# Scaling the first attention's probabilities on GpSimd instead of ScalarE, with the engines' orders rewritten

## The chip, the cores and the metric

One Trainium2 chip, all 8 of its cores, one launch. Each core takes one batch element of the input (128 rows of 512 features) and runs the whole program on it; the weights are read from HBM by every core. The time is device microseconds (us) of the slowest core; the median of three runs counts.

## What is computed

Four layers, each an attention-like block and a feed-forward block, with a layer norm ahead of each and the block's result added to `x`:

```
x = x + autocorrelation(layernorm(x), ctx)            # "L0", by Fourier matrices
x = x + linear with weights quantized to 8 bits       # "L0" ffn
x = x + attention(layernorm(x), ctx)                  # "L1": 32 heads, 8 key/value heads, softmax
x = x + linear + gated low-rank experts               # "L1" ffn
x = x + group attention                               # "L2"
x = x + per-head gelu MLP on permuted features        # "L2" ffn
x = x + causal attention(layernorm(x), ctx), rotary   # "L3": 32 heads, 8 key/value heads
x = x + w3' (silu(w1' x) * (w2' x))                   # "L3" ffn, w' = NF4 rounding of w in blocks of 64
```

In an attention the scores of a head are turned to probabilities by `exp(score - max)`, divided by their sum over the keys. That division is what the change moves.

## The kernel before

The program is written engine by engine: each engine has one queue, executed in order, and the engines meet by semaphores. Two kinds of work share the queues.

**The chain** is the model itself, from the first norm to the last block. Its two large parts are the attentions L1 ("the first attention" below) and L3 ("the second"). Each goes through 8 groups of 4 heads. In a group TensorE makes queries from a 1 MB block of weights, then scores; VectorE takes their negated maximum (`negmax`, L1043); ScalarE takes the exponentials with their sums (L844); VectorE inverts the sums (`recip`, L1058); ScalarE multiplies each of the four heads' probabilities by its inverted sum (L861, four instructions of 128x128); TensorE transposes them, ScalarE copies that out (L856), TensorE makes the heads' outputs, ScalarE copies these out (L867, L869), TensorE multiplies by the output weights into a bank that collects all groups. At the end VectorE adds this bank to `x` (L1064). In the second attention VectorE also rotates queries (L1052 to L1054) and keys (`krot`, L1079 to L1081), and GpSimd adds their halves (L496 and L490).

**The decoding** is work on weights alone: the NF4 rounding of w1, w2, w3. It goes through 17 tiles (128x1024; two of them 128x704) and has to be done by the last block, so it lies beside everything else. For a tile VectorE takes the blocks' maxima (L1197 to L1201), GpSimd scales the tile (L503), ScalarE takes 11 sign functions (L923, L940), VectorE adds ten of them up (L1216, one "step" each), while GpSimd makes four further levels by steep slopes, clips and adds (L532, L541, L546). VectorE adds GpSimd's part (L1220) and multiplies by the blocks' maxima (L1227); TensorE transposes the result and ScalarE copies it out (L950, L956).

How both are interleaved is written out: a table for each engine (`SYNC_ORDER` to `GPSIMD_ORDER`) says how many instructions or short runs of which thread come next. In them `c` is the chain, `s` the decoding's steps, `p` the first signs, `n` GpSimd's scaling of tiles, `k` keys and values, `t` the transposes of decoded weights, and `q`, `o`, `i`, `l` are loads.

```
yield slot(3.5)
act.wait_ge(b_recip, G + 1)
for h in range(GROUP):
    i = act.activation(prob[:, G % 2, h], prob[:, G % 2, h], ACT.Copy, scale=recip[:, h:h + 1])
i.then_inc(b_prob, 1)
```

Of the kernel before, what the change touches and what calls it, by code (L numbers as in the profile page):

```python
# [16 lines left out]
ALU = mybir.AluOpType  # L17
# [4 lines left out]
P = 128  # L22
# [3 lines left out]
N_KV = 8  # L26
GROUP = 4
# [154 lines left out]
def turned_before(n):  # L182
# [6 lines left out]
    "i12 k3 i1 q3 o2 i1 k5 i2 q1 k1 l2 q1 l1 q1 l2 i1 l2 i1 k1 l1 q1 k1 l1 o1 l2 q1 o1 l4 o1 l3 q1 l3 o1 l1 o1 k1 l4 q1 l2 o2 l1 k4 q1 o1 k1 q3 o2 q2 o2 q1 "  # L189
    "o3 "  # L190
)
TENSOR_ORDER = (
    "c3 w2 k2 c2 w1 c1 k2 c2 k1 c1 k1 c1 k1 c1 t1 c1 k1 t1 c2 k1 c1 t1 c4 t1 c1 t1 c3 t1 c7 t1 c3 t1 c2 k1 c3 t1 c7 t1 c3 t1 c1 k1 c1 t1 c3 k1 c1 t1 c1 k1 "
    "c1 t1 c4 k1 t1 c1 t1 c1 k1 c2 k1 t1 c2 t1 k1 c2 t1 c3 t1 c11 t1 c10 t1 c4 t1 c3 t1 c2 t1 c2 t3 c2 t1 c1 t1 c1 t2 c2 t2 c1 "
)
SCALAR_ORDER = (
# [5 lines left out]
)  # L202
VECTOR_ORDER = (
# [3 lines left out]
)  # L207
GPSIMD_ORDER = (
    "c1 n2 s9 n1 s6 c2 s3 c2 s2 n1 s4 c1 s9 n1 s9 n1 s11 n1 s13 n1 s12 n1 s5 k2 s1 c1 s5 n1 s1 c1 k1 s5 c2 s1 k1 c1 s2 c1 n1 s1 k1 s8 k1 s2 c1 n1 s1 k1 s3 "
    "c1 k1 s5 c1 n1 s2 c1 s8 c1 s2 n1 s3 c1 s3 k1 s3 c1 s2 n1 s3 c1 s2 c1 s9 n1 s9 n1 c1 s5 n1 s19 "  # L210
# [3 lines left out]
def program(nc, w, out):  # L214
    with ExitStack() as stack:
# [241 lines left out]
        def _(pool):  # L457
# [26 lines left out]

            def rotated_keys():
                yield
                for g in range(N_KV):
                    yield
                    pool.wait_ge(k_rot, g + 1)
                    pool.tensor_tensor(kT[1][:, g], krot[:, 0], krot[:, 1], ALU.add).then_inc(b_kT, 1)  # L490
# [67 lines left out]
            in_turn(GPSIMD_ORDER, c=in_order(norms(), chain(), rotations()), k=rotated_keys(), n=scaled(), s=rises())  # L558
# [247 lines left out]
        def _(act):  # L806
# [27 lines left out]
            def attention(layer):  # L834
                for g in range(-1, N_KV + 1):
# [21 lines left out]
                    if 0 <= g < N_KV:  # L857
                        yield slot(3.5)
                        act.wait_ge(b_recip, G + 1)
                        for h in range(GROUP):  # L860
                            i = act.activation(prob[:, G % 2, h], prob[:, G % 2, h], ACT.Copy, scale=recip[:, h:h + 1])  # L861
                        i.then_inc(b_prob, 1)
# [107 lines left out]
        def _(dve):  # L970
# [65 lines left out]
            def attention(layer):  # L1036
                for g in range(-1, N_KV):
# [271 lines left out]
```

## Time and profile before

| | |
|---|---|
| runs of the kernel | 411.17, 411.80, 412.25 us; median 411.8 |
| the profiled execution | 413.23 us; span of its slowest core (core 1) 411.4 us |
| spans of the eight cores | 404.6 to 411.4 us |
| busy share: TensorE, VectorE, ScalarE, GpSimd | 81, 85, 73, 77 % |
| first attention, first `negmax` to its sum into `x` | 68.35 to 173.94 us |
| second attention, its norm to its sum into `x` | 243.62 to 360.32 us |
| last block, from there to the end | 360.32 to 411.4 us |

The span runs from the first to the last instruction of a core; the run's time holds a little more. An engine's busy share is an average over stages with different limits; waits are named by the engine that waits and by the instruction that ended the wait.

### The profile page before, as it was taken

How to read it: one execution, taken by the hardware profiler on the slowest of the kernel's cores; microseconds unless marked ns; L12 is line 12 of the kernel's file. 1: busy time of each engine (PE TensorE's matmuls, PEld its weight loads, DVE VectorE, ACT ScalarE, POOL GpSimd, SP SyncE). 2: the span in 40 equal slices, each digit the busy share in tenths (PEclk: the TensorE clock that was granted, in tenths of full speed). 3: DMA queues.
4: the chain of work that ended last, by engine and by line, in shares of the span. 5: the costliest groups of instructions: out<-in, count | busy, mean ns of one | idle time of the engine just before them, and what ended most of it. 6: DMA issues, size and time to landing. Idle time of an engine off the chain costs nothing.

```text
span 411.4 us, 5387 instructions; the slowest of 8 cores (404.6 to 411.4 us)
## 1 busy us (share of the span) xinstructions
PE 331.3 (81%) x1696; PEld 248.4 (60%) x1696; DVE 350.5 (85%) x473; ACT 299.7 (73%) x531; POOL 314.9 (77%) x248
## 2 busy tenths in 40 slices
PE   0768788787989998976617968787889998969996
PEld 0364578664768763543417847774676663359984
DVE  3289999999797789997889999999999998899882
ACT  1338559999899999944544868597889978886850
POOL 1928879998979998988543987699898459987970
PEclk9959899997888888867757778989978887767888
DMA  7992438997387574031110553334743434000000
GB/s 205 276 345 101 152 95 225 267 291 254 123 229 264 153 246 180 11 104 51 51 51 2 172 187 124 133 131 143 273 153 123 170 126 172 9 2 2 0 0 27
DMA packets 16796, 57.82 MB, mean 141 GB/s; under 512 B 4992, under 2 KB 6528, under 8 KB 12416
## 3 DMA queue, kind: packets, MB, share of 16 engines
q1 hardware_dynamic: 14320, 48.89, 36.7%
q10 hardware_dynamic: 2448, 8.59, 6.4%
q8 instruction: 14, 0.23, 0.3%
q14 instruction: 14, 0.11, 0.1%
HBM read 57.21 MB, written 0.26 MB: 140 GB/s over the span
## 4 chain that ended last, share of the span: by engine, by line
DVE 23%; PE 23%; ACT 10%; issue 8%; POOL 7%; DMA 3%; DVEq 1%; ACTq 0%; POOLq 0%; SPq 0%
PE ps L563 21%; DVE ps L1216 11%; ACT sign L923 5%; DMA o_ring<-in_o 3%; POOL pooled L546 3%; DVE u L1227 2%; DVE ps L1220 2%; PE ps L572 1%; DVE absmax L1197 1%; POOL slope L541 1%; POOL slope L532 1%; DVE rot_b L1054 1%; DVE rot_b L1053 1%; DVE xn L982 1%; ACT prob L844 1%
## 5 line engine op out<-in xcount | busy, mean ns | idle before, releaser
L1216 DVE SCALAR_TENSOR_TENSOR ps<-sign,ps 128x1024 f32<-128x1024 bf16 (+1 forms) x170 | 201.9, 1187 | 18.2 <-ACT sign L923 5.0
L923 ACT ACTIVATE sign<-v,shift 128x1024 bf16<-128x1024 f32 (+1 forms) x170 | 183.5, 1124 | 11.6 <-DVE ps L1216 8.4
L546 POOL TENSOR_TENSOR pooled<-pooled,slope 128x1024 f32<-128x1024 f32 (+1 forms) x51 | 116.2, 2278 | 3.2
L532 POOL TENSOR_SCALAR slope<-v 128x1024 f32<-128x1024 f32 (+1 forms) x68 | 69.8, 1026 | 6.3 <-POOL pooled L546 1.8
L563 PE MATMUL ps<-o_ring,oT 128*128 128x512 f32 x128 | 70.1, 699 | 2.0 <-DMA o_ring<-in_o 1.3
L563 PE MATMUL ps<-xnT,q_ring 128*128 128x128 f32 x512 | 68.8, 300 | 0.7 <-ACT xnT L816 0.7
L563 PEld LDWEIGHTS ps<-xnT,q_ring 128*128 128x128 f32 x512 | 67.5, 217 | 1.0 <-ACT xnT L816 1.0
L503 POOL TENSOR_TENSOR v<-v,inv 128x1024 f32<-128x1024 f32 (+1 forms) x17 | 31.6, 1857 | 37.5 <-DVE inv L1201 37.5
L541 POOL TENSOR_SCALAR slope<-slope 128x1024 f32<-128x1024 f32 (+1 forms) x51 | 51.7, 1013 | 3.0
L563 PEld LDWEIGHTS ps<-o_ring,oT 128*128 128x128 f32 x128 | 27.0, 222 | 32.5 <-issue 30.7
L563 PEld LDWEIGHTS ps<-ctxT,kv_ring 128*128 128x128 f32 x128 | 19.4, 227 | 13.4 <-issue 13.3
L563 PE MATMUL ps<-ctxT,kv_ring 128*128 128x128 f32 x128 | 20.8, 316 | 7.9 <-ACT w12T L880 6.1
L563 PE MATMUL ps<-xnT,w12T 128*128 128x128 f32 x176 | 26.4, 326 | 0.7 <-ACT xnT L816 0.7
L844 ACT ACTIVATE prob<-ps,negmax 128x128 f32<-128x128 f32 x64 | 22.7, 373 | 5.7 <-DVE negmax L1043 5.7
L563 PEld LDWEIGHTS ps<-xnT,w12T 128*128 128x128 f32 x176 | 26.0, 241 | 1.0 <-ACT xnT L816 1.0
L940 ACT ACTIVATE ps<-v,shift 128x1024 f32<-128x1024 f32 (+1 forms) x17 | 18.6, 1094 | 9.8 <-DVE u L1227 8.6
L861 ACT ACTIVATE prob<-prob,recip 128x128 f32<-128x128 f32 x64 | 20.7, 408 | 6.1 <-DVE recip L1058 4.4
L1220 DVE TENSOR_TENSOR ps<-ps,pooled 128x1024 f32<-128x1024 f32 (+1 forms) x17 | 20.3, 1193 | 2.6 <-DVE ps L1216 0.9
L1197 DVE TENSOR_REDUCE absmax<-v 128x16 f32<-128x1024 f32 (+1 forms) x17 | 20.0, 1176 | 1.4 <-DVE region L1227 0.4
L563 PE MATMUL ps<-kv_ring,ctxT 128*128 128x128 f32 x128 | 20.3, 312 | 0.0
L496 POOL TENSOR_TENSOR qT<-rot_a,rot_b 128x512 f32<-128x512 f32 x8 | 10.2, 1270 | 11.9 <-DVE rot_b L1054 11.8
L563 PEld LDWEIGHTS ps<-kv_ring,ctxT 128*128 128x128 f32 x128 | 19.1, 228 | 0.0
(178 smaller groups left out, 489.1 us busy)
## 6 DMA issues: line engine op xcount, KB each, us to landing
q_ring<-in_q SPq DMA_DIRECT2D x16, 1024.0 KB, 8.1
o_ring<-in_o SPq DMA_DIRECT2D x16, 1024.0 KB, 8.2
kv_ring<-in_kv SPq DMA_DIRECT2D x16, 512.0 KB, 5.2
v<-in_gates ACTq DMA_DIRECT2D x11, 512.0 KB, 6.6
v<-in_downs ACTq DMA_DIRECT2D x4, 512.0 KB, 5.6
region<-in_w SPq DMA_DIRECT2D x1, 1024.0 KB, 9.0
region<-in_wb SPq DMA_DIRECT2D x1, 1024.0 KB, 7.4
v<-in_downs ACTq DMA_DIRECT2D x2, 352.0 KB, 4.5
```

The costliest lines, as they stand in the source:

```text
L503: pool.tensor_tensor(blocks(tile_v(n)), blocks(tile_v(n)), across(inv, n), ALU.mult).then_inc(s_scaled, 1)
L532: pool.tensor_scalar(tile_slope(n, j % 2), v_n, factor * STEEP, -at * STEEP, ALU.mult, ALU.add).then_inc(s_pool_step, 1)
L541: pool.tensor_scalar(t if j else sum_n, t, low + rise, low, ALU.min, ALU.max).then_inc(s_pool_step, 1)
L546: pool.tensor_tensor(sum_n, sum_n, tile_slope(n, j % 2), ALU.add).then_inc(s_pooled if j == levels - 1 else s_pool_step, 1)
L563: return pe.matmul(o, l, r, start=first, stop=last)
L844: i = act.activation(prob[:, G % 2, h], scores(G)[:, chunk(h)], ACT.Exp, bias=negmax[:, h:h + 1], accum_out=sums[:, h:h + 1])
L861: i = act.activation(prob[:, G % 2, h], prob[:, G % 2, h], ACT.Copy, scale=recip[:, h:h + 1])
L923: act.activation(tile_sign(n, k), tile_v(n), ACT.Sign, bias=shift[:, SIGNED[k + 1]:SIGNED[k + 1] + 1], scale=shifts[SIGNED[k + 1]][0]).the ...
L940: act.activation(tile_sum(n), tile_v(n), ACT.Sign, bias=shift[:, k:k + 1], scale=shifts[k][0]).then_inc(s_first, 1)
L1197: dve.tensor_reduce(a, blocks(tile_v(n)), AX.X, ALU.max, apply_absolute_value=True)
L1216: dve.scalar_tensor_tensor(tile_sum(n), tile_sign(n, k), half_rise(SIGNED[k + 1]), tile_sum(n), ALU.mult, ALU.add).then_inc(s_step, 1)
L1220: dve.tensor_tensor(tile_sum(n), tile_sum(n), pooled_part(n), ALU.add).then_inc(s_added_pool, 1)
```

## The change

In the first attention GpSimd multiplies a group's four heads in one instruction (128x512), the inverted sums broadcast along the keys. ScalarE's four instructions stay in the second attention alone. VectorE's inversion of the next group's sums, which overwrites `recip`, now waits for that product. And all five tables are written anew.

```
+            def probabilities():
+                for g in range(N_KV):
+                    yield group_slot(0, g, 3.5)
+                    pool.wait_ge(b_recip, g + 1)
+                    pool.tensor_tensor(prob[:, g % 2], prob[:, g % 2], recip[:].unsqueeze(2).broadcast_to([P, GROUP, P]), ALU.mult).then_inc(b_prob, 1)
...
-            in_turn(GPSIMD_ORDER, c=in_order(norms(), chain(), rotations()), k=rotated_keys(), n=scaled(), s=rises())
+            in_turn(GPSIMD_ORDER, c=in_order(norms(), chain(), probabilities(), rotations()), k=rotated_keys(), n=scaled(), s=rises())
...
-                    if 0 <= g < N_KV:
+                    if layer == 1 and 0 <= g < N_KV:
                         yield slot(3.5)
                         act.wait_ge(b_recip, G + 1)
...
                         dve.wait_ge(b_exp, G + 1)
+                        if G:
+                            dve.wait_ge(b_prob, G)
                         dve.reciprocal(recip[:], sums[:]).then_inc(b_recip, 1)
...
-    "c1 n2 s9 n1 s6 c2 s3 c2 s2 n1 s4 c1 s9 n1 s9 n1 s11 n1 s13 n1 s12 n1 s5 k2 s1 c1 s5 n1 s1 c1 k1 s5 c2 s1 k1 c1 s2 c1 n1 s1 k1 s8 k1 s2 c1 n1 s1 k1 s3 "
+    "c1 n2 s11 n1 s5 c2 s5 c3 s1 n1 s9 n1 s2 c1 s5 c1 s6 n1 s1 c1 s5 c1 s5 n1 s7 c1 s3 n1 s1 c1 s8 c1 s3 n1 s3 k2 s1 c1 s6 k1 s2 n1 s5 c2 k1 s4 n1 s9 c2 k1 "
```

What the rewritten tables move, counted in the two orders of VectorE: how many of the 170 steps (L1216), of the 17 additions of GpSimd's part (L1220), codings (L1227) and maxima (L1197), and of the 8 key rotations (L1079) stand ahead of a point of the chain.

| ahead of | before: steps, additions, codings, maxima, rotations | changed |
|---|---|---|
| third norm (ahead of the first attention) | 10, 0, 0, 2, 0 | 10, 1, 1, 3, 0 |
| first `negmax` of the first attention | 16, 1, 1, 3, 0 | 18, 1, 1, 3, 0 |
| first attention's sum into `x` | 67, 6, 6, 8, 1 | 78, 7, 7, 9, 3 |
| seventh norm (ahead of the second attention) | 90, 9, 9, 11, 5 | 101, 10, 10, 12, 7 |
| first `negmax` of the second attention | 100, 9, 9, 11, 7 | 105, 10, 10, 12, 7 |
| second attention's sum into `x` | 146, 14, 14, 16, 8 | 151, 15, 15, 17, 8 |

GpSimd, from its addition to `x` behind the third norm to its part of the fourth norm: 6 scalings, 24 slopes, 24 clips, 18 adds, 1 key addition before; 7, 27, 27, 19 and 2 now, and the 8 products.

GpSimd, in the midst of the first attention, about one tile; before:

```order
L541 TENSOR_SCALAR pooled<-slope 128x1024
L541 TENSOR_SCALAR slope<-slope 128x1024
L532 TENSOR_SCALAR slope<-v 128x1024
L546 TENSOR_TENSOR pooled<-pooled,slope 128x1024
L541 TENSOR_SCALAR slope<-slope 128x1024
L532 TENSOR_SCALAR slope<-v 128x1024
L503 TENSOR_TENSOR v<-v,inv 128x1024
L546 TENSOR_TENSOR pooled<-pooled,slope 128x1024
```

and now (L489 is the product, L509, L538, L547 and L552 are the lines that were L503, L532, L541 and L546):

```order
L509 TENSOR_TENSOR v<-v,inv 128x1024
L552 TENSOR_TENSOR pooled<-pooled,slope 128x1024
L489 TENSOR_TENSOR prob<-prob,recip 128x512
L538 TENSOR_SCALAR slope<-v 128x1024 x2
L547 TENSOR_SCALAR pooled<-slope 128x1024
L547 TENSOR_SCALAR slope<-slope 128x1024
L538 TENSOR_SCALAR slope<-v 128x1024
L489 TENSOR_TENSOR prob<-prob,recip 128x512
L552 TENSOR_TENSOR pooled<-pooled,slope 128x1024
```

The products stand between the decoding's instructions, here the third behind a scaling and an add, and the fourth behind five more.

VectorE, from the norm ahead of the second attention to its first `negmax`; before:

```order
L982 TENSOR_SCALAR xn<-x,mean_var,rstd 128x512
L1216 SCALAR_TENSOR_TENSOR ps<-sign,ps 128x1024 x3
L1079 TENSOR_TENSOR krot<-ps,cosk 128x128
L1080 TENSOR_TENSOR krot<-ps,sink 64x128
L1081 TENSOR_TENSOR krot<-ps,sink 64x128
L1216 SCALAR_TENSOR_TENSOR ps<-sign,ps 128x1024 x2
L1052 TENSOR_TENSOR rot_a<-ps,cosT 128x512
L1053 TENSOR_TENSOR rot_b<-ps,sinT 64x512
L1054 TENSOR_TENSOR rot_b<-ps,sinT 64x512
L1079 TENSOR_TENSOR krot<-ps,cosk 128x128
L1080 TENSOR_TENSOR krot<-ps,sink 64x128
L1081 TENSOR_TENSOR krot<-ps,sink 64x128
```

(then five more steps and the `negmax`), and now:

```order
L988 TENSOR_SCALAR xn<-x,mean_var,rstd 128x512
L1224 SCALAR_TENSOR_TENSOR ps<-sign,ps 128x1024 x3
L1058 TENSOR_TENSOR rot_a<-ps,cosT 128x512
L1059 TENSOR_TENSOR rot_b<-ps,sinT 64x512
L1060 TENSOR_TENSOR rot_b<-ps,sinT 64x512
L1224 SCALAR_TENSOR_TENSOR ps<-sign,ps 128x1024
L1049 TENSOR_REDUCE negmax<-ps 128x4
```

Six steps and two key rotations have left this stretch; they stand earlier now.

TensorE, the end of its queue (L776 transposes decoded weights, `region<-o_ring` are L563's products of the last matrix); before:

```order
L776 MATMUL ps<-ident,region 128x128 x4
L563 MATMUL ps<-region,o_ring 128x256 x15
L776 MATMUL ps<-ident,region 128x128 x6
L776 MATMUL ps<-ident,region 96x128
L563 MATMUL ps<-region,o_ring 128x256 x7
```

and now:

```order
L782 MATMUL ps<-ident,region 128x128 x4
L569 MATMUL ps<-region,o_ring 128x256 x11
L782 MATMUL ps<-ident,region 128x128 x6
L782 MATMUL ps<-ident,region 96x128
L569 MATMUL ps<-region,o_ring 128x256 x11
```

The last transposes now stand four products earlier, ahead of products that can be made while their copies run.

## Rows read from the trace of the kernel before

**Rows 1.** Busy share by engine: busy us, share of the span, instructions

```profile
PE 331.3 (81%) x1696; PEld 248.4 (60%) x1696; DVE 350.5 (85%) x473; ACT 299.7 (73%) x531; POOL 314.9 (77%) x248
```

**Rows 2.** Stages: busy us of PE, PEld, DVE, ACT, POOL; granted clock, DMA

```profile
68.35:173.94 105.59, 95.33 (x480) 67.85 (x479) 91.16 (x99) 100.29 (x211) 95.93 (x70) 0.84 0.65 204
240.22:360.32 120.10, 102.04 (x519) 74.21 (x519) 112.05 (x138) 99.64 (x189) 96.46 (x75) 0.84 0.39 138
360.32:411.40 51.08, 43.65 (x257) 39.51 (x255) 39.05 (x42) 30.28 (x38) 33.29 (x28) 0.77 0.02 6
```

**Rows 3.** ScalarE's four products a group, in the first attention: count, busy us, mean ns

```profile
L861 ACT ACTIVATE prob<-prob,recip 128x128 f32<-128x128 f32 x32 | 10.5, 425 | 0.6 <-ACT sign L923 0.4 <-DVE recip L1058 0.2
```

**Rows 4.** VectorE's waits in the first attention: us in total, times, longest

```profile
DVE ps L1216 <- ACT sign L923: 5.0, 6, 2.0
DVE recip L1058 <- ACT prob L844: 1.6, 1, 1.6
DVE ps L1216 <- ACT ps L940: 1.4, 2, 0.9
```

**Rows 5.** GpSimd's waits from 57.86 to 174.5 us

```profile
POOL v L503 <- DVE inv L1201: 5.7, 5, 2.4
POOL slope L532 <- POOL pooled L546: 0.8, 5, 0.2
```

**Rows 6.** VectorE in order of time: start, us, instruction; decoding without a wait

```profile
56.27 1.23 DVE L1220 TENSOR_TENSOR ps<-ps,pooled 128x1024 f32<-128x1024 f32 x1
...
58.84 1.22 DVE L1197 TENSOR_REDUCE absmax<-v 128x16 f32<-128x1024 f32 x1
...
60.56 7.88 DVE L1216 SCALAR_TENSOR_TENSOR ps<-sign,ps 128x1024 f32<-128x1024 bf16 x6
68.35 0.69 DVE L1043 TENSOR_REDUCE negmax<-ps 128x4 f32<-128x512 f32 x1
...
165.04 0.28 DVE L1079 TENSOR_TENSOR krot<-ps,cosk 128x128 f32<-128x128 f32 x1
...
165.95 7.89 DVE L1216 SCALAR_TENSOR_TENSOR ps<-sign,ps 128x1024 f32<-128x1024 bf16 x6
```

**Rows 7.** GpSimd in order of time: add, clip, slope, add

```profile
76.18 2.36 POOL L546 TENSOR_TENSOR pooled<-pooled,slope 128x1024 f32<-128x1024 f32 x1
78.62 1.07 POOL L541 TENSOR_SCALAR slope<-slope 128x1024 f32<-128x1024 f32 x1
79.77 1.04 POOL L532 TENSOR_SCALAR slope<-v 128x1024 f32<-128x1024 f32 x1
80.89 2.37 POOL L546 TENSOR_TENSOR pooled<-pooled,slope 128x1024 f32<-128x1024 f32 x1
```

**Rows 8.** GpSimd's instructions by shape: count, busy us, mean ns, idle before

```profile
L503 POOL TENSOR_TENSOR v<-v,inv 128x1024 f32<-128x1024 f32 x15 | 28.8, 1922 | 34.5 <-DVE inv L1201 34.5
L496 POOL TENSOR_TENSOR qT<-rot_a,rot_b 128x512 f32<-128x512 f32 x8 | 10.2, 1270 | 11.9 <-DVE rot_b L1054 11.8
L490 POOL TENSOR_TENSOR kT<-krot 128x128 f32<-128x128 f32 x8 | 3.7, 457 | 2.0 <-DVE krot L1081 1.8
L503 POOL TENSOR_TENSOR v<-v,inv 128x704 f32<-128x704 f32 x2 | 2.7, 1366 | 3.0 <-DVE inv L1201 3.0
```

**Rows 9.** GpSimd at the fourth norm, behind the first attention

```profile
175.80 0.22 POOL L465 TENSOR_SCALAR var<-mean_var 128x1 f32<-128x1 f32 x1 [1.34 <-DVE mean_var L979]
```

**Rows 10.** TensorE in order of time: the second attention's first scores

```profile
255.51 1.05 PE L563 MATMUL ps<-kT,qT 128*128 128x128 f32 x8
```

**Rows 11.** VectorE: the second attention's first `negmax`

```profile
260.77 0.68 DVE L1043 TENSOR_REDUCE negmax<-ps 128x4 f32<-128x512 f32 x1
```

**Rows 12.** VectorE: the last tile is coded

```profile
402.02 0.89 DVE L1227 SCALAR_TENSOR_TENSOR region<-ps,absmax 128x704 f32<-128x704 f32 x1
```

**Rows 13.** TensorE at the end: the last transposes and products

```profile
403.01 1.11 PE L776 MATMUL ps<-ident,region 128*128 128x128 f32 x7 [0.28 <-issue]
404.82 3.97 PE L563 MATMUL ps<-region,o_ring 128*128 128x256 f32 x14 [0.69 <-ACT region L956]
```

More of the change, by code:

```diff
@@ L188 @@
 SYNC_ORDER = (
-    "i12 k3 i1 q3 o2 i1 k5 i2 q1 k1 l2 q1 l1 q1 l2 i1 l2 i1 k1 l1 q1 k1 l1 o1 l2 q1 o1 l4 o1 l3 q1 l3 o1 l1 o1 k1 l4 q1 l2 o2 l1 k4 q1 o1 k1 q3 o2 q2 o2 q1 "
-    "o3 "
+    "i14 k2 i1 k1 q2 o2 k1 q1 k2 o1 k1 i1 k1 l3 k1 l2 q1 k1 q1 l1 i1 l1 q1 l1 k1 l1 i1 l2 o1 l3 q1 l1 q1 l1 k1 o2 l5 q1 o1 l8 o1 k1 o1 k1 o2 k1 q2 k2 q4 o1 "
+    "q1 o1 q1 o4 "
 )
 TENSOR_ORDER = (
-    "c3 w2 k2 c2 w1 c1 k2 c2 k1 c1 k1 c1 k1 c1 t1 c1 k1 t1 c2 k1 c1 t1 c4 t1 c1 t1 c3 t1 c7 t1 c3 t1 c2 k1 c3 t1 c7 t1 c3 t1 c1 k1 c1 t1 c3 k1 c1 t1 c1 k1 "
-    "c1 t1 c4 k1 t1 c1 t1 c1 k1 c2 k1 t1 c2 t1 k1 c2 t1 c3 t1 c11 t1 c10 t1 c4 t1 c3 t1 c2 t1 c2 t3 c2 t1 c1 t1 c1 t2 c2 t2 c1 "
+    "c3 k2 c1 w2 c1 w1 c1 k2 c2 k1 t1 k1 t1 c2 k1 c1 k1 t1 c1 k1 c1 t1 c2 k1 c2 t1 c5 t1 c5 t1 c3 t1 c4 t1 c1 t1 c8 t1 k1 c1 t1 c2 k1 c3 t2 c1 k1 c5 k1 t1 "
+    "c3 k1 t1 c1 t1 c1 k1 c1 t1 c3 t1 k1 t1 c5 t1 c3 t1 c24 t1 c2 t1 c1 t1 c3 t1 c1 t2 c1 t1 c1 t1 c2 t2 c1 t2 c2 "
 )
 SCALAR_ORDER = (
[5 rows of a table removed]
[5 rows of a table added]
 )
 VECTOR_ORDER = (
[3 rows of a table removed]
[3 rows of a table added]
 )
 GPSIMD_ORDER = (
-    "c1 n2 s9 n1 s6 c2 s3 c2 s2 n1 s4 c1 s9 n1 s9 n1 s11 n1 s13 n1 s12 n1 s5 k2 s1 c1 s5 n1 s1 c1 k1 s5 c2 s1 k1 c1 s2 c1 n1 s1 k1 s8 k1 s2 c1 n1 s1 k1 s3 "
-    "c1 k1 s5 c1 n1 s2 c1 s8 c1 s2 n1 s3 c1 s3 k1 s3 c1 s2 n1 s3 c1 s2 c1 s9 n1 s9 n1 c1 s5 n1 s19 "
+    "c1 n2 s11 n1 s5 c2 s5 c3 s1 n1 s9 n1 s2 c1 s5 c1 s6 n1 s1 c1 s5 c1 s5 n1 s7 c1 s3 n1 s1 c1 s8 c1 s3 n1 s3 k2 s1 c1 s6 k1 s2 n1 s5 c2 k1 s4 n1 s9 c2 k1 "
+    "s1 c1 s1 k1 c1 n1 s7 k1 s2 c1 s2 n1 s1 c1 s2 c1 s6 c1 s4 n1 s2 c1 s2 k1 s5 c1 s1 n1 s2 c1 s5 k1 s2 n1 c1 s9 c1 s2 n1 s9 c1 s4 n1 s12 "
 )
```

16 rows, old and new, of tables (SCALAR_ORDER, VECTOR_ORDER) are left out of this document.

## The prediction

> **What bounds the kernel now.** I read the busy shares first, then the stages, then who waits in the stage that the change touches. Over the whole span VectorE is the busiest engine, 350.5 of 411.4 us [rows 1]: the reader should see that the decoding, not TensorE, fills the program. The stages tell more [rows 2]. In the first attention, 105.6 us long, ScalarE is busy for 100.3 us, GpSimd for 95.9, TensorE for 95.3 and VectorE for 91.2: all four are nearly full. In the second attention VectorE is busy for 112.1 of 120.1 us. In the last block, 51.1 us long, it is TensorE that leads, with 43.7 us at a granted clock of 0.77. So what the change saves on ScalarE is wanted only in the first attention, and every engine that it could hand the room to is nearly full there.
>
> **What the change takes away.** ScalarE's 32 products of the first attention are busy for 10.5 us, 425 ns each [rows 3]. That frees ScalarE, not the end: what it is worth is what VectorE lost to ScalarE. In this stage VectorE waited 5.0 us for signs, 1.4 us for first signs and 1.6 us for the exponentials' sums [rows 4], in all 8.0 us. More than 8.0 us can't come from there.
>
> **What the new tables put into the same stage: VectorE.** This is the largest part of the change, larger than the product. By the count of the tables VectorE now does, between the first `negmax` and the attention's sum into `x`, 60 steps instead of 51, 6 additions, codings and maxima instead of 5 each, and 3 key rotations instead of 1. Durations are taken from start to start, where nothing waits [rows 6]: six steps go from 60.56 to 68.35, 1.30 us each; an addition and a coding from 56.27 to 58.84, 2.57; a maximum with its inverse from 58.84 to 60.56, 1.72; a key rotation from 165.04 to 165.95, 0.91. So 9 x 1.30 + 2.57 + 1.72 + 2 x 0.91 = 17.8 us more in a queue with at most 8.0 us to give: this stage grows by 9.8 to 17.8 us by VectorE. It also starts later: ahead of the third norm stand an addition, a coding and a maximum more, 2.57 + 1.72 = 4.3 us, and by the first `negmax` two steps more, 2.6 us. VectorE had no gap of note there, so both count.
>
> **GpSimd.** Its waits in this stage are 5.7 + 0.8 = 6.5 us [rows 5]. It gets one scaling, three slopes, three clips and one add more, which is part of a further tile, one key addition, and the 8 products. Start to start an add takes 2.44 us, a clip 1.15, a slope 1.12 [rows 7]; a scaling takes 1.92, a key addition 0.46 [rows 8]. That is 1.92 + 3 x 1.12 + 3 x 1.15 + 2.44 + 0.46 = 11.6 us. No row shows the product itself. The nearest is the scaling, which too has an operand broadcast along the row: 1366 ns at 704 columns and 1922 at 1024 [rows 8], so 1.74 ns a column, and 1.03 us at 512; with the 0.08 us that an add shows from its end to the next start, 1.11 us. Its bounds are the 128x128 addition below, 0.46 + 0.08 = 0.54, and the plain 128x512 addition above, 1.27 + 0.08 = 1.35 us [rows 8]. I take 1.11, as it is the same kind of operand: 8 x 1.11 = 8.9 us, with 4.3 and 10.8 as its ends. Together 20.5 us more, of which 6.5 at most fall into former waits: GpSimd needs 14.0 to 20.5 us more between its additions behind the third and its part of the fourth norm. The fourth norm's root stands behind all of it in GpSimd's queue, so it can't come sooner. Before, GpSimd was there 1.34 us early [rows 9]. The start is 4.3 us later, so the fourth norm is later by 4.3 + 14.0 - 1.3 = 17.0 us, even if GpSimd never waits. VectorE's floor for the same point is 2.6 + 9.8 = 12.4 us; the later of the two holds, GpSimd's. The added wait of VectorE's inversion for the product of the group before has behind it all of VectorE's queue; by the tables a tile's worth of steps stands between the two, so I cost it at nothing, and price it as a rival.
>
> At this point a rule of the Trainium skill speaks against the row. Its page "Perfetto Trace Analysis", section "Optimization Strategy", says to find the gaps of the most contended engine within a regime and to make what ends them finish sooner; that is what freeing ScalarE does. By this rule alone the stage would shrink by the 8.0 us of gaps and the kernel would take about 404 us; by the queues the next stage starts 17.0 later. The trace can't settle it, for it has no stage with the room left free.
>
> **Between the attentions** both orders hold the same decoding (23 steps, 3 of each of the rest, 4 rotations): nothing.
>
> **Entry of the second attention.** Six steps and two rotations less stand ahead of the first `negmax`, 6 x 1.30 + 2 x 0.91 = 9.6 us. Only a part is gained, for then the chain is late next: the first scores end at 255.51 + 1.05 = 256.6 us [rows 10], the `negmax` began at 260.77 [rows 11]. So 4.2 us are gained, and VectorE waits for the rest. From there to the sum into `x` both orders hold the same 46 steps: nothing.
>
> **The last block** has 5 steps, an addition, a coding and a short maximum less on VectorE, some 10.4 us (the short maximum taken as 1.35). But here TensorE is dense. Before, VectorE's last coding ended at 402.91 [rows 12] and TensorE came to the transposes that wait for it at 403.01 with 0.28 us idle [rows 13]: both were ready together. Take VectorE's part away and TensorE stays. What is gained is the 0.28, the 0.69 us for the copy of the last transposes [rows 13], now covered by four products, and four transposes fewer, 0.6 by the seven that take 1.11 [rows 13]: 1.5 us.
>
> **The sum**: 17.0 - 4.2 - 1.5 = 11.3 us more. The profiled execution took 413.23 us, 1.4 above the median of 411.8, so I add to the median: 423.1 us. With the product at its lower bound it is 4.6 less, 418.5, which is also where VectorE's floor alone leads (12.4 - 4.2 - 1.5 = 6.7); if GpSimd keeps its 6.5 us of waits it is 429.6. So the forecast's own range is 418 to 430.
>
> **The rivals.**
> *Faster, the last block gives all of it back.* The 10.4 us taken from the last block shorten it in full, GpSimd's products cost little, and VectorE loses its 8.0 us of gaps: 12.4 - 4.2 - 10.4 = -2.2, so 409.6 us. The place is TensorE's queue in the last block; it decides when TensorE gets through in 51.1 - 10.4 = 40.7 us. At the clock of 0.77 its 43.7 us of work don't fit; at the full 2.4 GHz they would be 33.6 us, and with the 7.4 us in which it waits 41.0: just so. For it: the stage is longer than VectorE's work there. Against: no late stage here was granted more than 0.84 [rows 2]. Chance 0.08. Beyond it lies the gain of all 8.0 us of gaps with nothing in their place, 403.8 us: VectorE's and GpSimd's added work would have to hide in waits that no row shows. Chance 0.02. The rule of the Trainium skill above ("Perfetto Trace Analysis", "Optimization Strategy") is on the side of this last case.
> *No change.* As before, with a clock of about 0.9 in the last block: 43.7 x 0.77 / 0.9 = 37.3 us, which saves 6.4 and the 1.5: 12.4 - 4.2 - 7.9 = 0.3, so 412.1 us. Chance 0.07.
> *Slower still, a new wait.* The product stands behind a scaling and an add in GpSimd's queue (1.92 + 2.44 = 4.4 us); where it is late, the transposes, the exponentials two groups on and VectorE's next inversion wait, and with it the steps behind it. Two or three groups of eight at 4.4 us are 9 to 13 us on top: about 434 us. For it: GpSimd's queue is full. Against: two buffers of probabilities. Chance 0.12.
> The forecast keeps 0.71.
>
> **How the numbers follow.** About 0.3%, 1.2 us, is what a measurement of this kernel can tell from no change. Faster: the first rival with the gain beyond it, 0.08 + 0.02 = 0.10. Same: the second, 0.07. Slower: the forecast and the third, 0.83. The range of 412 to 430 us holds the forecast's own and about half of the second rival; it leaves out the first, the third and the tails, 0.2.
>
> **What would show it.** In the changed profile: GpSimd over 95% busy in the first attention, and that stage 115 us or longer; a product of 1.0 to 1.1 us; the first attention's sum into `x` at 187 us or later; a wait of VectorE of some 5 us for queries or scores behind the seventh norm; the last block 49 to 50 us long, with VectorE idle in it for over 15 us. Wrong if the first attention takes no more than 110 us, or if the last block falls below 45 us. If the inversions (now L1066) wait for GpSimd by more than 3 us in all, the third rival is at work.

## The result and the profile after

The changed kernel took 423.71 us (median of 4 runs, 421.31 to 427.25), the kernel before 411.49 us (median of 4, 410.24 to 412.25): a ratio of 1.029, 95% interval 1.025 to 1.032, so 12.2 us slower. The longest of the four runs fell in a slower state (a lower granted clock on some cores); the ratio, and the medians and ratios of the experiments below, leave such runs out, and without it the changed kernel's median is 423.1 us. The profiled execution took 423.1 us, its slowest core (core 3) 421.0 us, the other seven 415.6 to 418.3.

Where the time went is clearer on the median of the eight cores than on the slowest one, for core 3 lost time of its own (below). Each row is the start of a VectorE instruction (the last one the end of the last addition to `x`), median of the eight cores in each trace:

| point of the chain | before | changed | later by | forecast |
|---|---|---|---|---|
| third norm | 55.5 | 59.25 | 3.75 | 4.3 |
| first `negmax` of the first attention | 68.0 | 70.1 | 2.0 | 2.6 |
| fourth norm | 175.35 | 192.35 | 17.0 | 17.0 |
| norm ahead of the second attention | 241.6 | 258.25 | 16.65 | 17.0 |
| its first `negmax` | 259.3 | 272.8 | 13.55 | 12.8 |
| second attention's sum into `x` | 357.7 | 372.85 | 15.15 | 12.8 |
| end | 406.25 | 415.25 | 9.0 | 11.3 |

The busy shares of the slowest core:

```profile
PE 323.9 (77%) x1696; PEld 243.0 (58%) x1696; DVE 356.2 (85%) x473; ACT 290.3 (69%) x499; POOL 320.3 (76%) x256
```

Against [rows 1] they say next to nothing. The stages do (columns as in [rows 2]: length, then busy time of PE, PEld, DVE, ACT, POOL, the granted clock, DMA). First attention, second attention and last block, on the slowest core:

```profile
70.75:193.72 122.97, 107.36 (x514) 79.11 (x513) 111.01 (x119) 104.97 (x195) 114.44 (x85) 0.77 0.56 179
259.44:376.74 117.30, 93.55 (x491) 69.11 (x491) 104.17 (x124) 89.98 (x179) 92.06 (x71) 0.90 0.36 123
376.74:421.00 44.26, 36.87 (x253) 33.47 (x253) 29.31 (x32) 23.24 (x31) 21.13 (x19) 0.92 0.02 7
```

and the first attention on core 1, which stands for the seven others (116.76 to 116.81 us on all of them):

```profile
69.50:186.26 116.76, 93.22 (x514) 68.26 (x512) 107.53 (x118) 104.32 (x194) 111.84 (x83) 0.91 0.60 191
```

Set beside [rows 2]: the first attention grew from 105.6 us (104.5 on the median core) to 116.8; ScalarE, which the change was to free, does 104 us of work there instead of 100, since the tables gave it more signs (L929, 61 on core 1 instead of 50) than the product took away. GpSimd rose from 95.9 to 111.8. The last block shrank from 51.1 to 44.3.

The product costs what was estimated, 1.07 us (columns: count, busy us, mean ns, idle before):

```profile
L489 POOL TENSOR_TENSOR prob<-prob,recip 128x512 f32<-128x512 f32 x8 | 8.5, 1067 | 3.2 <-DVE recip L1066 3.2
```

GpSimd's waits in the first attention, on core 1, are one line where [rows 5] had 6.5 us (us in total, times, longest):

```profile
POOL slope L538 <- POOL pooled L552: 0.6, 4, 0.2
```

From 59.27 to 191.74 us its queue has hardly another gap: on the median core GpSimd's work from its addition behind the third norm to its part of the fourth grew from 110.1 to 129.3 us, 19.2 us where the prediction had 20.5, and its waits shrank from 6.9 to 1.0 us. Its instructions on the way, on core 1: the first product, which VectorE's inversion had released 10.6 us earlier (72.56 + 0.17), and its part of the fourth norm:

```profile
83.36 1.05 POOL L489 TENSOR_TENSOR prob<-prob,recip 128x512 f32<-128x512 f32 x1
...
190.81 0.22 POOL L465 TENSOR_SCALAR var<-mean_var 128x1 f32<-128x1 f32 x1 [0.17 <-issue]
191.17 0.57 POOL L467 TENSOR_TENSOR rstd<-var,power 128x1 f32<-128x1 f32 x1
```

In [rows 9] GpSimd came to that norm 1.34 us early and waited for VectorE's mean; now VectorE waits for GpSimd's root. VectorE on core 1, at the fourth norm, and at the entry of the second attention:

```profile
72.56 0.17 DVE L1066 RECIPROCAL recip<-sums 128x4 f32<-128x4 f32 x1
...
191.78 0.55 DVE L988 TENSOR_SCALAR xn<-x,mean_var,rstd 128x512 f32<-128x512 f32 x1 [2.59 <-POOL rstd L467]
...
266.72 0.69 DVE L1058 TENSOR_TENSOR rot_a<-ps,cosT 128x512 f32<-128x512 f32 x1 [4.24 <-PE ps L569]
...
271.54 0.69 DVE L1049 TENSOR_REDUCE negmax<-ps 128x4 f32<-128x512 f32 x1 [1.47 <-PE ps L569]
```

The last two rows answer to [rows 10, 11]: 4.24 + 1.47 = 5.7 us of waits for queries and scores, the "some 5 us" that the prediction named. No inversion waits for GpSimd in the first attention (VectorE's waits there are 0.9 us for exponentials and 0.8 us for first signs), so the third rival was not at work by its own sign. TensorE does wait in this stage for ScalarE's copies of the transposed probabilities. Before and now, core 1:

```profile
PE ps L563 <- ACT probT L856: 1.6, 2, 1.0
...
PE ps L569 <- ACT probT L862: 13.2, 7, 5.4
```

With the product back on ScalarE (run 1 below, core 0) that wait is 15.3 us, so it came with the tables and not with the product.

The end of TensorE's queue on core 1, which answers to [rows 13]:

```profile
402.28 0.63 PE L782 MATMUL ps<-ident,region 128*128 128x128 f32 x4 [0.74 <-ACT region L962]
402.74 4.92 PE L569 MATMUL ps<-region,o_ring 128*128 128x256 f32 x22
407.86 0.96 PE L782 MATMUL ps<-ident,region 128*128 128x128 f32 x7 [0.20 <-issue]
408.65 4.92 PE L569 MATMUL ps<-region,o_ring 128*128 128x256 f32 x22
```

The 0.69 us in front of the last products are gone, as said, and 22 products take 4.92 us, 224 ns each, where 14 took 3.97, 284 ns each: the clock, 1.00 there against 0.81 before.

Core 3 lost 6.2 us more in its first attention. TensorE there, in order of time:

```profile
122.97 5.83 PE L569 MATMUL ps<-xnT,q_ring 128*128 128x128 f32 x32 [1.99 <-DMA q_ring<-in_q]
```

A block of queries came 2 us late; from there on the steps, the inversions and GpSimd's queue slipped one behind the other, by 2 us at first and 6 us at the attention's end. Some of it comes back: VectorE's wait for GpSimd's root is short here, so the fourth norm is 125.8 us behind the first `negmax` on this core and 122.3 on the others, 3.5 us more.

### The profile page after: what moved, and what is told of

Read it like the earlier page. It is cut to its first block and busy times, and to the rows that moved or that the text cites. A ratio compares the mean times of both kernels' runs of the same rounds, so it can differ in the third digit from the quotient of the medians.

```text
span 421.0 us, 5378 instructions; the slowest of 8 cores (415.6 to 421.0 us)
## 1 busy us (share of the span) xinstructions
PE 323.9 (77%) x1696; PEld 243.0 (58%) x1696; DVE 356.2 (85%) x473; ACT 290.3 (69%) x499; POOL 320.3 (76%) x256
## 5 line engine op out<-in xcount | busy, mean ns | idle before, releaser
L929 ACT ACTIVATE sign<-v,shift 128x1024 bf16<-128x1024 f32 (+1 forms) x170 | 183.4, 1122 | 14.1 <-DVE ps L1224 10.5
L552 POOL TENSOR_TENSOR pooled<-pooled,slope 128x1024 f32<-128x1024 f32 (+1 forms) x51 | 116.1, 2276 | 2.7
L569 PE MATMUL ps<-xnT,q_ring 128*128 128x128 f32 x512 | 73.0, 312 | 3.3 <-DMA q_ring<-in_q 2.0
L569 PEld LDWEIGHTS ps<-xnT,q_ring 128*128 128x128 f32 x512 | 71.7, 228 | 4.3 <-DMA q_ring<-in_q 2.3
L538 POOL TENSOR_SCALAR slope<-v 128x1024 f32<-128x1024 f32 (+1 forms) x68 | 69.0, 1014 | 6.5 <-POOL pooled L552 2.1
L569 PE MATMUL ps<-o_ring,oT 128*128 128x512 f32 x128 | 64.1, 648 | 1.0 <-ACT oT L873 0.8
L547 POOL TENSOR_SCALAR slope<-slope 128x1024 f32<-128x1024 f32 (+1 forms) x51 | 51.4, 1008 | 3.0
L509 POOL TENSOR_TENSOR v<-v,inv 128x1024 f32<-128x1024 f32 (+1 forms) x17 | 31.2, 1837 | 18.9 <-DVE inv L1209 18.8
L569 PEld LDWEIGHTS ps<-o_ring,oT 128*128 128x128 f32 x128 | 25.2, 208 | 28.3 <-issue 26.0
L569 PE MATMUL ps<-ctxT,kv_ring 128*128 128x128 f32 x128 | 21.7, 325 | 9.5 <-issue 7.2
L569 PE MATMUL ps<-xnT,w12T 128*128 128x128 f32 x176 | 21.8, 288 | 1.0 <-DVE o_ring L1241 0.7
L569 PEld LDWEIGHTS ps<-xnT,w12T 128*128 128x128 f32 x176 | 21.3, 203 | 1.6 <-issue 0.9
L578 PE MATMUL ps<-ident,u 128*128 128x128 f32 x88 | 15.3, 304 | 8.5 <-DVE u L1235 4.1
L465 POOL TENSOR_SCALAR var<-mean_var 128x1 f32<-128x1 f32 x8 | 2.9, 356 | 24.9 <-DVE mean_var L985 24.5
L956 ACT COPY w12T<-ps 128x512 f32<-128x512 f32 x22 | 12.9, 588 | 12.3 <-PE ps L578 12.3
```

What stands on the lines that cost most here:

```text
L509: pool.tensor_tensor(blocks(tile_v(n)), blocks(tile_v(n)), across(inv, n), ALU.mult).then_inc(s_scaled, 1)
L538: pool.tensor_scalar(tile_slope(n, j % 2), v_n, factor * STEEP, -at * STEEP, ALU.mult, ALU.add).then_inc(s_pool_step, 1)
L547: pool.tensor_scalar(t if j else sum_n, t, low + rise, low, ALU.min, ALU.max).then_inc(s_pool_step, 1)
L552: pool.tensor_tensor(sum_n, sum_n, tile_slope(n, j % 2), ALU.add).then_inc(s_pooled if j == levels - 1 else s_pool_step, 1)
L569: return pe.matmul(o, l, r, start=first, stop=last)
L578: i = pe.transpose(o[:, chunk(c)], src(c), ident[:])
```

## The experiments

Each kernel was profiled and timed beside the kernel before on the same chip. Where one core is quoted, it is named; the clock differs from core to core and from run to run, so lengths of a stage are compared at equal clock.

**1. The tables alone.** The changed kernel, with the product back on ScalarE:

```
-                    if layer == 1 and 0 <= g < N_KV:
+                    if 0 <= g < N_KV:
...
-            in_turn(GPSIMD_ORDER, c=in_order(norms(), chain(), probabilities(), rotations()), ...
+            in_turn(GPSIMD_ORDER, c=in_order(norms(), chain(), rotations()), ...
```

and eight `c` more in `SCALAR_ORDER`, eight fewer in `GPSIMD_ORDER`.

> All five new tables stay, but the product goes back to ScalarE (eight places in its queue, where GpSimd did it); GpSimd's eight products are gone. Theory A (the decoding that the tables pull into the first attention is the cost; the product adds little): GpSimd falls from full to some 93% there, VectorE keeps its 111 us of work and ScalarE gets 10 us onto 107, so the stage stays at 114 to 120 us and the kernel at 419 to 427 us. Theory B (the product on GpSimd is the cost: its work, or its lateness in the chain): the stage falls back to 104 to 108 us and the kernel to 411 to 415 us.

426.55 us, ratio to before 1.037 (1.030 to 1.043). The first attention took 121.3 to 123.0 us, longer than theory A had it; core 0:

```profile
71.80:193.10 121.30, 90.93 (x517) 67.26 (x516) 107.90 (x118) 114.05 (x227) 108.12 (x78) 0.94 0.57 183
```

Theory B falls, and A holds but for the stage's size: the loss is in the tables. Under these tables the product on GpSimd even helps (116.8 against 121.3 us). That fits the 10 us that it takes from ScalarE, which is at 114 of 121 us here; other places for the eight products in ScalarE's order were not tried.

**2. The product alone.** The kernel before, with the product on GpSimd: the changed kernel's `probabilities()` and VectorE's wait, and in the old tables eight `c` moved from ScalarE's to GpSimd's, each to the first place behind its inversion.

> The tables of the kernel before, with the product on GpSimd: eight places put into its queue right behind the inversions, eight taken from ScalarE's. Theory A: GpSimd's 8.5 us fit in part into its 6.5 us of waits and VectorE loses some of its 5.0 us of waits for signs, so the first attention takes 102 to 108 us (105.6 before) and the kernel 408 to 414 us. Theory B: each product is late behind instructions of up to 2.4 us, the first attention grows by 8 us or more and the kernel takes 417 us or more.

415.88 us, ratio 1.010 (1.007 to 1.014); the first attention took 107.3 to 108.7 us (before 103.2 to 105.6). Core 2, the stage, and in its waits the two that are new in size:

```profile
66.00:173.40 107.40, 84.62 (x481) 61.07 (x480) 93.31 (x99) 90.09 (x178) 102.68 (x78) 0.95 0.63 201
```

```profile
PE ps L579 <- POOL prob L490: 13.3, 4, 6.9
...
DVE ps L1225 <- ACT sign L930: 5.6, 3, 4.1
```

Neither theory's numbers were met. The room that ScalarE gets (90 us busy instead of 100) brings nothing: GpSimd's queue has no wait left but 0.6 us, TensorE waits 13.3 us for products and VectorE still waits 5.6 us for signs, one of them 4.1.

**3. Half of it.** As 2, for groups 2 to 5 alone (`POOL_GROUPS = (2, 3, 4, 5)`), where VectorE had waited for signs.

> As the product alone, but for groups 2 to 5 alone, where VectorE waited for signs; the other four groups stay on ScalarE. Theory A: 4.3 us of products fit into GpSimd's 6.5 us of waits, VectorE's 5.0 us of waits for signs shrink to 2 or less: 408 to 411 us, so faster than before by 0 to 3 us. Theory B: half of the loss of all eight groups, 414 us or more.

412.88 us, ratio 1.002 (0.9995 to 1.005): no difference, and no gain either. Four products fit into GpSimd's waits, but on core 2 VectorE's waits for signs shrank only from 4.7 to 3.7 us. Freeing ScalarE was worth nothing in either dose, with the products at these places.

**4. The fourth norm earlier in GpSimd's queue.**

```
-    ... s2 n1 s5 c2 k1 s4 n1 s9 c2 k1 "
+    ... s2 n1 s3 c1 s2 c1 k1 s4 n1 s9 "
```

> The changed kernel with GpSimd's part of the fourth norm two instructions (2.2 us) earlier in its queue. If GpSimd's queue alone sets the fourth norm (VectorE waited 2.6 us for its root there on seven of the cores), the norm and all behind it come 2.2 us earlier: 421 to 422 us. If something else sets what follows (VectorE's decoding, the chain on TensorE), nothing is gained: 423 to 424 us.

The norm came 2.2 us earlier (3.3 instead of 5.5 us behind the sum into `x`, on core 1), but the kernel took 427.06 us, ratio 1.035 (1.030 to 1.040), above both ranges: nothing was gained. Of the 2.2 us 0.4 are left at the norm ahead of the second attention (both counted from the first `negmax`, core 1). VectorE, core 1, two instructions that now run beside GpSimd's:

```profile
189.28 1.37 DVE L988 TENSOR_SCALAR xn<-x,mean_var,rstd 128x512 f32<-128x512 f32 x1 [0.34 <-POOL rstd L467]
...
195.84 0.94 DVE L1207 TENSOR_SCALAR inv<-absmax 128x16 f32<-128x16 f32 x1
```

and GpSimd at the same times:

```profile
189.33 1.04 POOL L547 TENSOR_SCALAR slope<-slope 128x1024 f32<-128x1024 f32 x1
...
195.72 1.04 POOL L547 TENSOR_SCALAR slope<-slope 128x1024 f32<-128x1024 f32 x1
```

In the changed kernel the first took 0.55 us, while GpSimd waited, and the second 0.17. Both end only behind GpSimd's instruction (at 190.65 against 190.37 us, and at 196.78 against 196.76). Together they cost VectorE 1.6 us, most of the 2.2; that nothing else took part is not shown. The long scaling is not new: at the same place in the kernel before it took 1.37 us too (core 1).

**5 to 7. Less work for one engine, and for two.** All on the changed kernel:

```
-pool.tensor_tensor(prob[:, g % 2], prob[:, g % 2], recip[:].unsqueeze(2).broadcast_to([P, GROUP, P]), ALU.mult)
+pool.tensor_tensor(prob[:, g % 2, 0:1], prob[:, g % 2, 0:1], recip[:, 0:1].unsqueeze(2).broadcast_to([P, 1, P]), ALU.mult)
...
-dve.scalar_tensor_tensor(tile_sum(n), tile_sign(n, k), half_rise(SIGNED[k + 1]), tile_sum(n), ALU.mult, ALU.add)
+w_ = (CODE_TILES[n][2] - CODE_TILES[n][1]) // (2 if n == 3 else 1)
+dve.scalar_tensor_tensor(tile_sum(n)[:, 0:w_], tile_sign(n, k)[:, 0:w_], half_rise(SIGNED[k + 1]), tile_sum(n)[:, 0:w_], ALU.mult, ALU.add)
```

Run 5 has the first edit, run 6 the second, run 7 both.

> The changed kernel, its product on GpSimd cut to one head of four (128x128; the other three heads keep their unscaled exponentials), everything else in place: some 0.6 us less for each of the eight, 4.7 us less work for GpSimd. Theory A (GpSimd's and VectorE's queues are both full in the first attention): the first attention's sum into x stays where it is within 1 us, since VectorE's queue is as full; the fourth norm comes up to 2.6 us earlier, for which VectorE waited; the kernel gains 0 to 2 us. Theory B (the product's lateness in the chain costs the time): the attention's sum and the end come 4 us or more earlier.

> The changed kernel with ten steps of VectorE, those of the fourth tile (in the first attention), on half of the columns (the other half of that tile keeps its first sign alone): 10 x some 0.6 = 6 us less work for VectorE there. Theory A: GpSimd's queue holds the fourth norm where it is (within 1.5 us); VectorE gets 4 us or more of new waits for GpSimd; the kernel gains 0 to 2 us. Theory C (VectorE's queue alone sets the stage): the fourth norm and the end come 4 to 6 us earlier.

> Both cuts together: the product on one head of four, and the fourth tile's ten steps on half of the columns. Theory A (both queues full, each holds the other's gain back): the fourth norm comes 4 to 6 us earlier, more than with the two cuts alone added up, and the kernel gains 3 to 5 us. Theories B and C: no more than the one cut that worked alone.

They took 425.07, 424.82 and 422.05 us; ratios to before 1.035 (1.028 to 1.041), 1.031 (1.028 to 1.035) and 1.025 (1.021 to 1.028), against 1.029 (1.025 to 1.032) of the changed kernel. The first attention with the narrow product (core 2), with the half tile of steps (core 2) and with both (core 6):

```profile
71.59:189.70 118.11, 93.41 (x514) 69.14 (x512) 108.85 (x119) 104.84 (x195) 109.21 (x85) 0.91 0.61 184
```

```profile
71.00:187.90 116.90, 91.25 (x514) 67.39 (x512) 103.10 (x118) 104.18 (x194) 111.99 (x83) 0.94 0.63 189
```

```profile
68.95:186.40 117.45, 92.86 (x514) 68.11 (x512) 103.45 (x119) 104.26 (x193) 109.04 (x85) 0.93 0.61 188
```

Against 116.8 us not one is shorter. With the narrow product GpSimd gets 4.0 us of waits for inversions in place of the work; with the half tile VectorE loses 4.4 us of work and has 4.5 us of waits for exponentials, where the changed kernel had 0.9; the waits for GpSimd that were expected are not there:

```profile
POOL prob L489 <- DVE recip L1066: 4.0, 3, 2.2
```

```profile
DVE recip L1066 <- ACT prob L850: 4.5, 3, 2.9
```

The fourth norm lies 122.3 us behind the first `negmax` in the changed kernel (core 1), 121.2 in run 5, 122.4 in run 6, 120.6 in run 7 (the same cores). So theories B and C fall, B only as far as the product's own length goes, for the narrow product kept its place in GpSimd's queue; and run 7's gain of 1.7 us is a third of what A asked for. What holds the stage then, a third queue or the chain's way round through the engines, these runs do not show. In run 7 ScalarE is busy for 104.3 of 117.5 us; VectorE waits for its exponentials, and ScalarE for VectorE's maxima, core 6:

```profile
DVE recip L1066 <- ACT prob L850: 4.3, 3, 2.9
...
ACT prob L850 <- DVE negmax L1049: 4.8, 5, 1.9
```

**8. Less of the decoding, on all three engines.** The fourth and sixth tiles at half width everywhere:

```
+        def wide(n):
+            _, a, b = CODE_TILES[n]
+            return (b - a) // (2 if n in (3, 5) else 1)
```

used for the width of `v`, `sign`, the sums, `pooled`, `slope` and the blocks' maxima.

> The changed kernel with the fourth and the sixth tile decoded on half of their columns by all three engines that decode (the other half is left out): some 16 us less for VectorE, 16 for GpSimd, 11 for ScalarE in the first attention, about what the tables pulled into it; orders and products stay. Theory A2 (the load on all three decoding queues is the cost; a cut in one or two of them, as in the runs before, is held back by the third): the first attention falls from 116.8 to 104 to 110 us and the kernel to 409 to 416 us. Theory D (where the new order puts the chain's steps and the late products is the cost, not the load): the first attention stays at 113 us or more and the kernel above 418 us.

419.95 us, ratio 1.022 (1.015 to 1.030). The first attention: 108.1 us on five cores and 108.7 on one, 112.2 and 117.2 on two cores at clocks of 0.78 and 0.79. Core 2 and core 5:

```profile
68.72:176.80 108.08, 89.60 (x513) 66.30 (x512) 94.39 (x119) 95.00 (x194) 96.91 (x83) 0.95 0.66 206
```

```profile
71.11:188.30 117.19, 105.13 (x517) 78.30 (x517) 95.53 (x118) 96.82 (x195) 98.98 (x84) 0.79 0.61 191
```

and VectorE's longest wait on core 5:

```profile
DVE negmax L1053 <- PE ps L573: 9.1, 3, 4.0
```

A cut of 13 us for VectorE, 15 for GpSimd and 9 for ScalarE gives back 8.7 us of the stage, with all orders kept: as far as the stage goes, as theory A2 had it and not as D had it. That ScalarE's share was needed is not shown: the cuts in one or two engines before, which gave none back, were of 4 to 5 us each, a third of these. Nor does it tell work from lateness, for what the chain's steps stand behind became shorter too. The kernel's time missed the range of 409 to 416; against the changed kernel's ratio of 1.029 (1.025 to 1.032) its own shows no clear gain. In the profiled execution (416.95 us) the slowest core is core 5, where at the lower clock TensorE, with 105 of 117 us, takes the place of the three.

**9. The loads of queries ahead of the experts'.**

```
-    ... l1 k1 l1 i1 l2 o1 l3 q1 l1 q1 l1 k1 o2 l5 q1 o1 ...
+    ... l1 k1 l1 i1 l2 o1 l2 q2 k1 o2 l8 q1 o1 ...
```

> The changed kernel with two loads of queries ahead of three loads of the experts' tables (two of them broadcast, 256 KB each) in SyncE's order. On one core of eight in the changed kernel, at the lowest clock, TensorE waited 2.0 us for such a block, which took 13 us to land, and its first attention took 123.0 us, where the others took 116.8. If that load's place is the cause: no core over 118 us, no wait for queries above 0.5 us, and the kernel at 418 to 421.5 us. If it is the clock or the traffic in any order: one or two cores still at 121 us or more, the kernel at 423 to 425 us.

425.04 us, ratio 1.032 (1.029 to 1.035), no gain. Core 6, at a clock of 0.77, still took 122.4 us, with TensorE's wait

```profile
PE ps L569 <- DMA q_ring<-in_q: 1.6, 1, 1.6
```

The place among these loads is not the cause. In the traces of the changed kernel and of runs 4 and 9, the four cores that took 122 us or more all show such a wait, of 1.6 to 2.5 us, all at a clock of 0.77; cores at 0.79 took 116.8 us. The two hundredths say little of the cause: in the changed kernel cores 2 and 3 both had a steady 0.81 from 90 to 122 us, and core 3 then fell to 0.62 and 0.73 in the two slices of 4 us in which the late block and the matmuls behind it lie. Why the block is late stays open.

**10 to 12. The last block.** Before any further run, the runs above held both tails at both clocks. The old tables (run 2, cores 0 and 2):

```profile
364.00:412.90 48.90, 43.66 (x257) 39.42 (x255) 39.01 (x42) 30.23 (x38) 33.34 (x28) 0.77 0.01 4
```

```profile
358.70:406.30 47.60, 39.22 (x257) 34.94 (x255) 38.95 (x42) 30.57 (x39) 33.73 (x28) 0.89 0.01 4
```

and the new ones (run 1, cores 6 and 0):

```profile
376.30:422.60 46.30, 41.95 (x253) 38.70 (x250) 29.42 (x32) 22.52 (x31) 21.14 (x19) 0.77 0.01 4
```

```profile
377.10:419.80 42.70, 37.23 (x253) 34.00 (x253) 29.29 (x32) 23.21 (x31) 21.14 (x19) 0.92 0.01 4
```

(These windows end with VectorE's last addition, some 2 us ahead of the span's end.) At 0.77 the new tables save 2.6 us. But with the old tables a better clock shortens the block by 1.3 us, with the new ones by 3.6. What holds the old tail, its decoding or its order of transposes? The kernel before with VectorE's last steps halved (run 10), the changed kernel with the same cut (run 11), and the kernel before with the last two tiles at half width on all three engines (run 12):

```
+w_ = (CODE_TILES[n][2] - CODE_TILES[n][1]) // (2 if n >= 15 else 1)
...
+        def part(t, n):
+            _, a, b = CODE_TILES[n]
+            return t[:, 0:(b - a) // (2 if n >= 15 else 1) // BLOCK * BLOCK]
```

The first line is that of runs 10 and 11, `part` cuts the operands of scaling, signs, steps, slopes, clips and adds in run 12.

> The kernel before, with the last two tiles' twenty steps of VectorE on half of their columns (the other half keeps its first sign alone): some 10 us less for VectorE in the last block, as the change took from it. Before, the last block (from the second attention's sum to the last sum) took 48.3 to 48.9 us at clocks of 0.77 to 0.81. Theory E (VectorE's decoding holds TensorE back there, so that a better clock was worth little: 47.5 us at 0.89 with the old tables): some 46 us at 0.77 and 42 to 43 us at 0.89 to 0.92. Theory F (the place of the last transposes in TensorE's order made the gain): 47 us or more at any clock.

> The changed kernel with the same cut in the last two tiles. Its last block takes 42.0 to 42.7 us at a clock of 0.92 and 46.3 us at 0.77 in all runs so far. Theory E (TensorE sets the changed kernel's last block): nothing changes, 41.5 to 42.7 us at 0.92 and 45.7 to 46.4 us at 0.77 to 0.79. Against it: if VectorE still sets it, 2 us or more are gained at equal clock.

> The kernel before with the last two tiles decoded on half of their columns by all three engines (scaling, signs, steps, slopes, clips, adds; the rest of them is left out), where the run before cut VectorE's twenty steps alone and VectorE then waited 6.0 us for GpSimd's part and 2.7 us for signs. Theory E2 (the decoding load in the last block holds TensorE back, on whichever of the three engines it is last): its last block takes 43 to 44.5 us at clocks of 0.89 to 0.93 (1 to 2 us over the changed kernel's 42.3, for the last transposes stand later and are more) and 46.5 to 48 us at 0.77. Theory F (the place of the last transposes in TensorE's order is what the change gained there): no shorter than with VectorE's cut alone, 45.5 us or more at 0.89 to 0.93 and 48 us or more at 0.77.

Run 10: 410.03 us, ratio 0.9985 (0.995 to 1.002); run 11: 419.85 us, 1.023 (1.017 to 1.028); run 12: 406.07 us, 0.989 (0.982 to 0.995). The last blocks of run 10 (core 4), run 11 (core 1) and run 12 (core 4):

```profile
356.70:402.60 45.90, 37.45 (x256) 33.72 (x254) 29.92 (x42) 30.48 (x39) 33.69 (x28) 0.93 0.01 4
```

```profile
372.20:414.00 41.80, 36.79 (x253) 33.82 (x253) 21.06 (x32) 23.80 (x33) 21.16 (x19) 0.92 0.01 4
```

```profile
355.40:397.70 42.30, 36.92 (x257) 33.84 (x254) 28.87 (x42) 22.28 (x39) 20.39 (x28) 0.92 0.01 4
```

Run 11 is as theory E had it: VectorE's 8 us less are worth about 0.5 us, TensorE sets the new tail. Run 10 is as neither had it: 45.9 us at 0.93, not 42 to 43, and 48.4 at 0.77, not 46. VectorE then waits for the two other decoders (core 5):

```profile
DVE ps L1221 <- POOL pooled L546: 6.0, 2, 3.9
...
DVE ps L1217 <- ACT sign L923: 2.7, 4, 1.3
```

Run 12 decides at 0.92: with all three lightened, the old order of transposes gives 42.3 us (cores 4 and 5), less than E2's 43 to 44.5 and what the changed kernel has at that clock. There theory F falls; what the last block gained is the decoding that left it. At 0.77 it stays open, for run 12 has no core there (its other six, at 0.85 to 0.86, took 44.1 to 45.0 us), and run 10's 48.4 us lie where theory F had them.

## Why the prediction came out, step by step

**The total** lay 0.6 us from the forecast, and that is in part luck. Two of its terms were off, in opposite directions, and in the two traces the median core ended 9.0 us later, not 11.3. The rest of the 12.2 us is not in any term of the sum: the profiled executions differ by 9.9 us, as the one before lay 1.7 us above the median of its kernel and the one after 0.6 below.

**The first attention and the fourth norm** came as worked out: 17.0 us later. On the median core GpSimd's stretch starts 3.6 us later (4.3 forecast) and is 13.4 us longer (12.7 forecast). GpSimd's queue nearly without a gap, full by the decoding pulled in, the product of 1.07 us (1.03 forecast), the fourth norm released by it. What was not foreseen is that GpSimd is not alone. The prediction let "the later of the two" queues hold the point, with VectorE's floor 4.6 us lower; runs 5 to 7 show that lightening either, or both, by 4 to 5 us moves it by less than 2 us; run 8, with three times that cut and ScalarE's too, moves it by 8.6. Which of the rest, ScalarE's queue or the chain between the engines, held run 7, no run tells: ScalarE alone was not lightened.

**The product** was costed at 8.9 us of GpSimd's time, all of it on the path. Run 1 gives it another sign: under the new tables its move back to ScalarE costs 4.5 us of the stage. The change's parts do not add up: tables alone about +15 us (426.55 against 411.98), product alone +4, together +12.

**Between the attentions** nothing, as said (-0.35).

**Entry and rest of the second attention**: -4.2 forecast, -1.5 measured. The entry gained 3.1 and the waits behind the norm were there; but 1.6 us were lost again up to the sum into `x`, where the forecast had nothing. This was not pursued.

**The last block** is the term that was mis-sized: -1.5 forecast, -6.15 measured (48.55 to 42.4 us by the table; on the slowest core 44.3 us to the span's end, under the 45 that the prediction named as its failure). The step that failed goes from "here TensorE is dense" to "Take VectorE's part away and TensorE stays": TensorE was dense at the clock of 0.77, and at a better one the old tail waits for the decoding. At 0.77 in both programs the gain is 2.6 us; at about 0.9 in both it is some 5 (47.6 at 0.89 against 42.7 at 0.92). The rest of the 6.15 is the clock of these two executions, 0.77 to 0.81 on all cores before and 0.92 after. The forecast took 0.77 for TensorE's own pace, from the argument that no late stage was granted more than 0.84. That was read on one core; on four others the second attention before had 0.90 or 0.91, and both programs' last blocks run at 0.77 in some cores and about 0.9 in others. With the old tail a clock of 0.89 is worth 1.3 us, with the new one 0.92 is worth 3.6. So the second rival's mechanism (a clock of about 0.9 in the last block) did come about, and still did not carry its sign, because the fourth norm's 17.0 us were real and the second attention returned less.

**The page of the Trainium skill** that spoke against the forecast ("Perfetto Trace Analysis", section "Optimization Strategy": find the gaps of the most contended engine and make what ends them finish sooner) can be weighed in part. The prediction turned it on VectorE's gaps, but in the first attention the busiest of the four is ScalarE, with 100.3 us, and VectorE, with 91.2, is the least busy [rows 2]. Runs 2 and 3 test that use of the rule: they aim at VectorE's waits for ScalarE's signs and gain nothing, with GpSimd, to which the work went, within 10 us of full itself.

## What to carry to other kernels

Where several engines of a stage are each about nine tenths full, a busy share tells little about who holds it: here moving work among them moved the wait, cuts of 4 to 5 us in one or two of them gave nothing, and only a larger cut in three at once shortened the stage. Count what a rewritten order brings into a stage, engine by engine, before what the edit itself costs; here the tables were worth about +15 us and the edit in the title between -3 and +4. And read the clock on all cores, with a tail that waits for another engine compared at equal clock, before a stage is called bound by TensorE.

## What the hardware showed that was not expected

- **A short VectorE instruction can last as long as GpSimd's beside it.** The 128x512 scaling of the norm took 1.37 us instead of 0.55 and a 128x16 `TENSOR_SCALAR` 0.94 instead of 0.17, each until GpSimd's 1.04 us clip beside it had ended (run 4). The Trainium skill, "SBUF — State Buffer", section "Who interferes with whom", says that VectorE's `tensor_scalar` in its two-port modes and GpSimd hold a shared pair of ports exclusively, so that the later one waits. The trace agrees that one waits, with 0.8 us each time; in the first pair VectorE's record begins 0.05 us ahead of GpSimd's, so it does not show which came first.
- **A product with a broadcast operand took GpSimd less than an addition of two full tiles**: 1.07 us at 128x512 against 1.27 us [rows 8]. No run has the same operation with both forms of operand.
- **The granted clock went by pairs of cores and changed from run to run of one program.** In one execution of the changed kernel cores 0, 1, 4 and 5 had 0.91 to 0.94 in the first attention and cores 2, 3, 6 and 7 had 0.77 to 0.79; in run 4 it was the other way round. It cost nothing in the first attention of the changed kernel (116.8 us at 0.79 and at 0.94 alike), and 3.6 us in the new last block. The means hide the levels. Slices of 4 us of the last block, TensorE busy for all or most of each, in the kernel before (core 1) and in the changed one (core 1):

```profile
380.00:384.00 4.00, 4.00 (x32) 4.00 (x32) 3.79 (x5) 4.00 (x5) 3.92 (x3) 0.81 0.00 0
```

```profile
376.00:380.00 4.00, 3.56 (x15) 2.94 (x16) 3.69 (x5) 4.00 (x6) 3.92 (x3) 0.50 0.00 0
...
388.00:392.00 4.00, 4.00 (x38) 4.00 (x37) 1.13 (x2) 3.97 (x6) 3.67 (x5) 1.00 0.02 4
```

In both kernels the block has a slice at 0.50 (1.2 GHz) near its beginning; ahead of it TensorE had been idle in part (busy for 2.1 and 2.8 us in two such slices of the kernel before, for 1.5 us in one of the changed kernel). The changed kernel then has 1.00 (2.4 GHz) and 38 matmuls in a slice, the kernel before a steady 0.81, between the two levels, and 32.
